# Last FFN of a four-layer block: routed rows that carry their weight, results added and stored by pairs, other PSUM banks, and fillers among transposes and router products

## The chip, the cores and the metric

One program runs on one core of a Trainium2 chip. The metric is the device time of one execution in microseconds (us); the kernel before has a median of 959.61 us over three runs. The five engines of the core have instruction streams of their own and meet at semaphores: PE (TensorE, matrix products), ACT (ScalarE), DVE (VectorE), POOL (GpSimd) and SP (SyncE, which here only issues DMAs). PE loads weights ahead (PEld) while a product runs. PE's clock is granted at one of two levels, 2.4 GHz (shown as 1.00) or 1.2 GHz (0.50).

## The reference

`x` has 8 batches of 128 rows of 256 numbers, so 1024 rows. Four layers follow each other, and each is `x = x + attention(layernorm(x), ctx)` and `x = x + ffn(layernorm(x))`. The change touches the FFNs of the last two layers, which are mixtures of experts. The last one (layer 3), cut to its core:

```python
logits = xf @ gate_w.T                       # 8 experts
probs = softmax(logits)
weights, indices = top_k(probs, 2)
weights = weights / weights.sum(-1)
combine = one_hot(indices, 8) weighted by weights
g, u = xf @ w_gate[e], xf @ w_up[e]          # 176 columns
out = sum_e combine[:, e] * ((silu(g) * u) @ w_down[e])
sh = silu(xf @ shw_gate) * (xf @ shw_up) @ shw_down      # 352 columns
out = out + sigmoid(xf @ shgate_w)[:, None] * sh
```

Layer 2 is alike, with 640 columns, a sigmoid router and two shared experts without a gate of their own.

## The kernel before

`build` runs eight sublayers one after another, each in a block of its own. Behind each block come `clear_and_free_semaphores` and a barrier over all engines. A last, small block stores `X` to the output with four DMAs of two batches each.

Both mixtures are built by `moe_ffn` (L2045 and before). It is called for layer 2 with `by_token=False` and `before=5`, and for layer 3 with `by_token=True` and `before=6`. `X` stays in SBUF all the time. The stage runs like this:

- **Front.** PE runs 14 fillers (`keep_busy`, L1102: a product of the identity with itself, of 128 columns, whose result nobody reads; the profile shows two instructions for each), then `turn_xn` transposes the normalised rows: for each of the two column halves `c`, one transpose for each of 8 batches (L1112). For `c == 0` each waits for its batch from DVE's layer norm (L113). ACT copies the four banks out (L1121). Then come the router products, two for each batch (L1715, 128 rows of weights against 8 or 9 columns; again two instructions each). DVE picks the two best experts of each row and computes their weights.
- **Shared pieces.** A piece `p` is a quarter of the rows (256) against one shared expert: `up` (L1728) for each chunk of 128 columns, ACT's Silu (L1843), DVE's product (`hidden`, L1949), `down` (L1742), and DVE's add into `X` (`add`, L1959). Layer 3 has 8 pieces of two chunks. Six of them run before the routed tiles and two behind them. Inside piece 0, behind its `up` products, PE counts ranks (`ranks`, L1751 and L1753), from which DVE works out to which slot each row goes (`slots`, L1914 to L1942).
- **Scatter.** In layer 3, POOL writes each of the 1024 rows twice (once for each chosen expert) into `named_rows` in HBM, with 16 indirect DMAs (L1674). A row of `named_rows` has 257 numbers: 256 of data, and the place in `token_results` where its result belongs. Between the first and second writing of a row POOL replaces this last number (L1670).
- **Routed tiles.** 23 tiles of 128 slots, each of one expert. SP loads a tile (L1625) into one of two buffers; POOL turns the place into an index (`place`, L1682); PE transposes (`turn_rows`, L1765), ACT copies (L1849), PE computes gate and up (`gate_up`, L1776), ACT Silu (L1863), DVE product (L1985), PE transposes (`turn_hidden`, L1786), DVE copies (L1989), PE computes the result (`down_tile`, L1795), ACT copies it (`copy_result`, L1855), and POOL scatters it to `token_results` (L1690). PE works on tile t+1 while the other engines serve tile t. Before the first tile PE waits for `x_done`, the adds of all six pieces.
- **End.** PE runs the last two shared pieces, behind a wait for all `y_ready`. When all results are written, SP gathers `token_results` with 8 DMAs of 256 KB (L1648), two for each pair of batches. DVE adds result times weight to `X`, one batch and one expert at a time (`routed_results`, L1977, 16 instructions of 256 columns), and last the piece 7 (L1959). Then come the block change and the four stores (L2439).

The eight PSUM banks in layer 3: `up` uses banks 0 to 3, `down` 4 to 7, `gate_up` 0, `turn_hidden` 3, `turn_rows` 5, `down_tile` 6 and 7, router and ranks 7.

Of the kernel before, what the change touches and what calls it, by code (L numbers as in the profile page):

```python
# [203 lines left out]
def l0_attention(nc, T, sem):  # L204
# [24 lines left out]
    with nc.Block() as block:  # L229

        @block.sync
        def _(sp):
# [5 lines left out]
            for g in range(2):  # L238
# [9 lines left out]
                         T.slot_zeros[:, 0:D + 1].unsqueeze(1).to_broadcast([P, SLOT_TILES, D + 1])).then_inc(slots_zeroed, 16)  # L248
# [856 lines left out]
def turn_xn(nc, pe, T, xn_ready, xn_turned, bank=0, source=None):  # L1105

    source = T.XN if source is None else source
    for c in range(DC):
        for b in range(B):
# [4 lines left out]
            if b % 4 == 3:  # L1114
                t.then_inc(xn_turned, 1)

# [391 lines left out]
def moe_ffn(nc, T, sem, name, shape, d_gate_up, d_down, d_router):  # L1508
# [12 lines left out]
    rows_in = [s("rows_in0"), s("rows_in1")]  # L1521
    n_y = 4 if shape.by_token else 2
# [38 lines left out]
    RESULT = weights[:, 0:2 * B * D].rearrange("p (k b d) -> p k b d", k=2, b=B)  # L1561

# [9 lines left out]
    if shape.by_token:  # L1572
        EXTENDED = take(B * (D + 1)).rearrange("p (b d) -> p b d", b=B)
# [3 lines left out]
        LOADED = take(2 * (D + 1)).rearrange("p (r d) -> p r d", r=2)  # L1577
        ROWS = LOADED[:, :, 0:D]
        PLACE = take(n_y, U32)
        Y = [take(D) for _ in range(n_y)]  # L1580
    GU = PS[:, 0:3, :].rearrange("p a n -> p (a n)")
    HT_PS = PS[:, 3:5, :].rearrange("p a n -> p (a n)")

    with nc.Block() as block:

        @block.sync
        def _(sp):
# [31 lines left out]
            def load_rows(t):  # L1619
                if t >= 2:  # L1620
                    sp.wait_ge(rows_turned, t - 1)
                if shape.by_token:
                    if t >= 2:
                        sp.wait_ge(place_ready, t - 1)
                    sp.dma_start(LOADED[:, t % 2, :], T.named_rows[t * P:(t + 1) * P, :]).then_inc(rows_in[t % 2], 16)  # L1625
# [852 lines left out]
```

## Time and profile before

| what | value |
|---|---|
| median of 3 runs | 959.61 us (956.67 to 965.28) |
| the profiled execution, its own time | 961.3 us |
| span of its instructions | 959.3 us |
| PE busy | 847.3 us, 88% of the span |
| DVE busy | 483.5 us, 50% |
| ACT busy | 299.7 us, 31% |
| POOL busy | 215.5 us, 22% |
| mean granted clock of PE | 0.948 |

The span goes from the first to the last instruction. All positions below are us from its start. The layer 2 FFN lies from about 438 to the layer 3 attention; the last FFN begins at 819.9 and ends with the span. A row of a timeline gives start, duration, engine, line, operation, its tiles, the number of instructions merged, and in brackets how long the engine was idle before and who released it.

### The profile page before, as it was taken

How to read it: one execution, taken by the hardware profiler on the slowest of the kernel's cores; microseconds unless marked ns; L12 is line 12 of the kernel's file. 1: busy time of each engine (PE TensorE's matmuls, PEld its weight loads, DVE VectorE, ACT ScalarE, POOL GpSimd, SP SyncE). 2: the span in 40 equal slices, each digit the busy share in tenths (PEclk: the TensorE clock that was granted, in tenths of full speed). 3: DMA queues.
4: the chain of work that ended last, by engine and by line, in shares of the span. 5: the costliest groups of instructions: out<-in, count | busy, mean ns of one | idle time of the engine just before them, and what ended most of it. 6: DMA issues, size and time to landing. Idle time of an engine off the chain costs nothing. (4 is left out here: it accounts for less than half of the span.)

```text
span 959.3 us, 15868 instructions
## 1 busy us (share of the span) xinstructions
PE 847.3 (88%) x6156; PEld 606.3 (63%) x6156; DVE 483.5 (50%) x1036; ACT 299.7 (31%) x479; POOL 215.5 (22%) x232
## 2 busy tenths in 40 slices
PE   4886767999999898998998999999998888898995
PEld 3773365444444776667886666666687566786764
DVE  4686886568883558345321222222226589442324
ACT  2244712335556135551111112112112332022330
POOL 1000001348879102000420000000050100253550
PEclk9999798679999999997999999999999999799998
DMA  7703217224200100006980111111032000632324
GB/s 238 236 7 102 80 39 186 67 52 137 62 3 2 56 1 1 3 3 224 392 313 5 35 38 33 39 39 33 23 89 66 1 2 2 193 103 79 110 89 137
DMA packets 63979, 79.65 MB, mean 83 GB/s; under 512 B 8787, under 2 KB 57155, under 8 KB 62627
## 3 DMA queue, kind: packets, MB, share of 16 engines
q1 hardware_dynamic: 58995, 68.08, 22.7%
q0 software_dynamic: 3408, 9.32, 2.8%
q10 hardware_dynamic: 1504, 1.25, 0.5%
q8 instruction: 51, 0.84, 0.4%
q14 instruction: 21, 0.17, 0.1%
HBM read 54.61 MB, written 23.61 MB: 82 GB/s over the span
## 5 line engine op out<-in xcount | busy, mean ns | idle before, releaser
L1776 PE MATMUL PS<-arena,XN 128*128 x368 | 134.0, 506 | 1.1 <-ACT XN L1849 1.1
L1728 PE MATMUL PS<-XNT,arena 128*128 128x256 f32 x448 | 103.4, 389 | 0.9 <-ACT CTX L1855 0.5
L1776 PEld LDWEIGHTS PS<-arena,XN 128*128 128x128 f32 x368 | 66.3, 190 | 51.7 <-issue 45.6
L981 DVE TENSOR_REDUCE arena<-PS 128x2 f32<-128x512 f32 x128 | 82.0, 685 | 29.8 <-PE PS L839 29.1
L1728 PEld LDWEIGHTS PS<-XNT,arena 128*128 128x128 f32 x448 | 87.0, 195 | 14.0 <-ACT CTX L1855 0.9
L1985 DVE TENSOR_TENSOR CTX<-CTX,PS 128x640 f32<-128x640 f32 (+1 forms) x46 | 26.7, 580 | 126.4 <-ACT CTX L1863 126.4
L948 ACT ACTIVATE arena<-PS 128x1024 f32<-128x1024 f32 x64 | 65.2, 1023 | 65.6 <-PE PS L861 60.9
L1102 PE MATMUL PS<-ident 128*128 128x128 f32 x546 | 72.1, 290 | 11.6 <-PEq L2434 10.9
L795 POOL TENSOR_TENSOR arena<-arena 128x1024 f32<-128x1024 f32 x32 | 75.1, 2353 | 29.9 <-PE PS L886 27.6
L1795 PE MATMUL PS<-arena,XN 128*128 x322 | 77.5, 380 | 1.6 <-DVE XN L1989 1.6
L1102 PEld LDWEIGHTS PS<-ident 128*128 128x128 f32 x546 | 69.4, 206 | 14.7 <-issue 13.0
L1949 DVE TENSOR_TENSOR arena<-CTX,PS 128x256 f32<-128x256 f32 x56 | 23.4, 421 | 99.2 <-ACT CTX L1843 99.2
L122 POOL TENSOR_TENSOR rstd<-vareps,minus_half 128x4 f32<-128x4 f32 x16 | 18.1, 1132 | 237.9 <-DVE vareps L109 237.9
L1863 ACT ACTIVATE CTX<-PS 128x640 f32<-128x640 f32 (+1 forms) x46 | 23.5, 510 | 129.2 <-PE PS L1776 129.2
L1795 PEld LDWEIGHTS PS<-arena,XN 128*128 128x128 f32 x322 | 57.7, 190 | 8.4 <-issue 2.1
L1704 POOL DMA_INDIRECT arena<-slot_results,arena x16 | 15.2, 949 | 211.4 <-DMA slot_results<-CTX 206.8
L839 PE MATMUL PS<-arena 73*128 73x256 bf16 x256 | 49.6, 304 | 10.2 <-DMA arena<-scr_q 5.2
L1843 ACT ACTIVATE CTX<-PS 128x256 f32<-128x256 f32 x56 | 21.3, 383 | 113.9 <-PE PS L1728 113.9
L1742 PE MATMUL PS<-arena 128*128 128x256 f32 x224 | 51.4, 381 | 3.7 <-DVE arena L1949 3.7
L1989 DVE COPY XN<-PS 128x640 f32<-128x640 f32 (+1 forms) x46 | 28.7, 625 | 44.9 <-PE PS L1786 44.9
L1742 PEld LDWEIGHTS PS<-arena 128*128 128x128 f32 x224 | 42.2, 190 | 11.0 <-DVE arena L1949 5.3
L876 PE MATMUL PS<-arena 128*32 128x256 f32 x512 | 44.4, 421 | 0.1
(305 smaller groups left out, 1319.5 us busy)
## 6 DMA issues: line engine op xcount, KB each, us to landing
arena<-in_l2f_gate_up SPq DMA_DIRECT2D x10, 1280.0 KB
arena<-in_l2f_down SPq DMA_DIRECT2D x10, 640.0 KB
scr_k<-arena SPq DMA_DIRECT2D x24, 192.0 KB, 2.5
arena<-scr_k SPq DMA_DIRECT2D x8, 576.0 KB
arena<-scr_q SPq DMA_DIRECT2D x24, 192.0 KB
arena<-in_l3f_gate_up SPq DMA_DIRECT2D x10, 352.0 KB
named_rows<-arena SPq DMA_DIRECT2D x1, 2955.5 KB, 27.4
arena<-named_rows SPq DMA_DIRECT2D x23, 128.5 KB, 2.1
```

What stands on the lines that cost most here:

```text
L795: nc.gpsimd.tensor_tensor(ES[:, q % 2, :, :], E[:, first, :, :], E[:, first + 1, :, :], ALU.add).then_inc(sum_ready, 1)
L839: t = nc.tensor.matmul(PS[:, n % 2, tc * POS:(tc + 1) * POS], QS[b % BUFS][0:MAX_ROW, k, tc * P:(tc + 1) * P], KS[b % BUFS][0:MAX_ROW, k, ...
L876: t = nc.tensor.matmul(PS[32 * j:32 * j + 32, 6 + b % 2, 0:POS], VZ[b * PC + c][:, g * P + 32 * j:g * P + 32 * j + 32], E[:, n % 4, j, :], ...
L948: nc.scalar.activation(E[:, n % 4, :, :].rearrange("p (a b) t -> p a (b t)", a=2), PS[:, 2 + 2 * (n % 2):4 + 2 * (n % 2), :], ACT.Exp, sca ...
L981: nc.vector.tensor_reduce(MX[:, b, PC * k:PC * k + PC], PS[:, (RING * (2 * b + k // HH) + k % HH) % 2, :].rearrange("p (c s) -> p c s", c=PC),
L1102: nc.tensor.matmul(T.PS[:, bank, 0:P], T.ident[:, :], T.ident[:, :], start=True, stop=True)
L1728: t = nc.tensor.matmul(PS[:, n % 4, half * QUARTER:(half + 1) * QUARTER], WSGU[p // 4][:, c, half * cols + starts[k]:half * cols + starts[ ...
L1742: t = nc.tensor.matmul(PS[:, 4 + p % 4, b * D:(b + 1) * D], HT[p % 2][:, k, b * S:(b + 1) * S], WSD[p // 4][:, k, :], start=(k == 0), stop ...
L1776: i = nc.tensor.matmul(GU[:, lo:hi], ROWST[:, t % 2, c, :], WGU[:, bass.ds(expert[t], 1), c, lo:hi], start=(c == 0), stop=(c == DC - 1))
L1795: i = nc.tensor.matmul(PS[:, 6 + t % 2, 0:D], GHT[:, t % 2, k, :], WD[:, bass.ds(expert[t], 1), k, :], start=(k == 0), stop=(k == chunks - 1))
L1985: nc.vector.tensor_tensor(GH[:, t % 2, :], GH[:, t % 2, :], GU[:, cols:2 * cols], ALU.mult).then_inc(gh_ready, 1)
L1989: nc.vector.tensor_copy(GHT[:, t % 2].rearrange("p k n -> p (k n)"), HT_PS[:, 0:chunks * P]).then_inc(ghT_ready, 1)
```

## The change

1. **Fillers, in both mixtures.** `turn_xn` gets `busy_bank=7`: one filler behind each of the eight transposes with `c == 0`. Five fillers stand behind the transposes, ahead of the wait for the last ACT copy, and one filler stands ahead of the router products of every odd batch (four). That is 17 fillers in each mixture.
2. **A row carries its weight.** `named_rows` has 258 numbers in a row, the last one the routing weight. DVE writes it for the first expert; POOL writes it for the second (one more copy in each half, and one more wait that covers both). ACT's `copy_result` multiplies by it (`scale` is the column `LOADED[:, t % 4, D + 1]`).
3. **Four row buffers in place of two.** SP's load of tile t (t from 4 on) waits for the turning and the place of tile t-4, and newly for `y_ready`, t-3: ACT's copy of the result of tile t-4, which still reads the weight.
4. **Other banks in layer 3.** `up` 0 to 2 (three, not four), `down` 3 and 4 (two, not four), `gate_up` 5, `turn_hidden` 6, `turn_rows` 7, `down_tile` 3 and 4. The wait for the six pieces' adds moves from ahead of the first `turn_rows` to the first two `down_tile`; the wait for all `y_ready` moves from ahead of piece 6 to its `down`.
5. **End.** The results of a pair of batches lie together in `token_results` (table `token_ids`), so SP gathers with 4 DMAs of 512 KB. DVE adds with 8 instructions of 512 columns without a weight (`routed_pair`). Three pairs are added ahead of the last piece's add, one behind it. SP stores each pair when its last add is done, inside the block. The small block at the end is gone.

```diff
-def turn_xn(nc, pe, T, xn_ready, xn_turned, bank=0, source=None):
+def turn_xn(nc, pe, T, xn_ready, xn_turned, bank=0, source=None, busy_bank=None):
...
+            if c == 0 and busy_bank is not None:
+                keep_busy(nc, T, busy_bank, 1)
...
             def load_rows(t):
-                if t >= 2:
-                    sp.wait_ge(rows_turned, t - 1)
+                if t >= n_rows:
+                    sp.wait_ge(rows_turned, t - n_rows + 1)
                 if shape.by_token:
-                    if t >= 2:
-                        sp.wait_ge(place_ready, t - 1)
+                    if t >= n_rows:
+                        sp.wait_ge(place_ready, t - n_rows + 1)
+                        sp.wait_ge(y_ready, t - n_rows + 1)
...
             for g in range(B // 2):
-                for k in range(2):
-                    first = SLOT_TILES * P + k * N + 2 * g * S
-                    sp.dma_start(RESULT[:, k, 2 * g:2 * g + 2, :],
-                                 T.token_results[first:first + 2 * S, :].rearrange("(b p) d -> p b d", b=2)).then_inc(gathered[g], 16)
+                first = SLOT_TILES * P + 4 * g * S
+                sp.dma_start(PAIRED[:, 2 * g:2 * g + 2].rearrange("p b k d -> p (b k) d"),
+                             T.token_results[first:first + 4 * S, :].rearrange("(j p) d -> p j d", j=4)).then_inc(gathered[g], 16)
+            for g in range(B // 2):
+                sp.wait_ge(final_ready, g + 1)
+                sp.dma_start(T.out[2 * g:2 * g + 2].rearrange("b p d -> p b d"), X[:, 2 * g:2 * g + 2, :]).then_inc(T.out_stored, 16)
+            sp.wait_ge(T.out_stored, 16 * (B // 2))
...
                             pool.wait_ge(first_scattered[half], 16 * B // 2)
-                            nc.gpsimd.tensor_copy(EXTENDED[:, half * B // 2:(half + 1) * B // 2, D],
-                                                  IDS[:, 1, half * B // 2:(half + 1) * B // 2]).then_inc(ids_set, 1)
-                            pool.wait_ge(ids_set, 2 + half)
+                            some = slice(half * B // 2, (half + 1) * B // 2)
+                            nc.gpsimd.tensor_copy(EXTENDED[:, some, D], IDS[:, 1, some]).then_inc(ids_set, 1)
+                            nc.gpsimd.tensor_copy(EXTENDED[:, some, D + 1], R.weight[:, 1, some]).then_inc(ids_set, 1)
+                            pool.wait_ge(ids_set, 3 + 2 * half)
...
-            turn_xn(nc, pe, T, xn_ready, xn_turned, source=XROWS)
+            turn_xn(nc, pe, T, xn_ready, xn_turned, source=XROWS, busy_bank=7)
+            keep_busy(nc, T, 7, 5)
             pe.wait_ge(xnT_ready, 4)
             pe.wait_ge(router_in, 16)
             for b in range(B):
+                if b % 2:
+                    keep_busy(nc, T, 6, 1)
...
+                if shape.by_token:
+                    nc.scalar.activation(Y[t % n_y], PS[:, y_bank(t), 0:D], ACT.Copy, scale=LOADED[:, t % n_rows, D + 1:D + 2]).then_inc(y_ready, 1)
+                    return
...
+                steps.mark(nc.vector.tensor_copy(EXTENDED[:, :, D + 1], R.weight[:, 0, :]))
...
+            def routed_pair(g):
+                dve.wait_ge(gathered[g], 16)
+                pair = slice(2 * g, 2 * g + 2)
+                steps.mark(nc.vector.tensor_tensor(X[:, pair, :], X[:, pair, :], PAIRED[:, pair, 0, :], ALU.add))
+                steps.settle()
+                nc.vector.tensor_tensor(X[:, pair, :], X[:, pair, :], PAIRED[:, pair, 1, :], ALU.add).then_inc(final_ready, 1)
...
+            if shape.by_token:
+                for g in range(B // 2 - 1):
+                    routed_pair(g)
+                add(pieces - 1)
+                dve.wait_ge(x_done, 2 * pieces)
+                routed_pair(B // 2 - 1)
+                return
```

## Rows read from the trace of the kernel before

**Rows 1.** Page, part 1: busy time, share of the span, instructions.
```profile
PE 847.3 (88%) x6156; PEld 606.3 (63%) x6156; DVE 483.5 (50%) x1036; ACT 299.7 (31%) x479; POOL 215.5 (22%) x232
```

**Rows 2.** Windows: busy per engine, then PEclk, DMA share, GB/s, at both router stretches.
```profile
447.00:450.00 3.00, 3.00 (x29) 3.00 (x28) 0.00 (x0) 0.00 (x0) 0.00 (x0) 1.00 1.05 405
450.00:453.50 3.50, 3.50 (x12) 2.88 (x13) 2.43 (x10) 1.54 (x2) 0.00 (x0) 0.57 1.06 382
...
826.00:829.50 3.50, 2.86 (x12) 2.15 (x11) 0.62 (x2) 1.97 (x4) 0.00 (x0) 0.50 1.03 334
829.50:836.40 6.90, 6.86 (x33) 6.86 (x33) 0.00 (x0) 0.00 (x0) 0.00 (x0) 0.50 1.08 326
836.40:839.70 3.30, 3.30 (x9) 2.67 (x10) 2.71 (x13) 0.00 (x0) 0.00 (x0) 0.51 1.09 323
839.70:841.50 1.80, 1.80 (x10) 1.59 (x9) 1.32 (x10) 1.05 (x3) 0.00 (x0) 1.00 1.09 330
```

**Rows 3.** Timeline of PE, front of layer 2's FFN.
```profile
437.95 6.09 PE L1102 MATMUL PS<-ident 128*128 128x128 f32 x28 [1.60 <-PEq L2434]
443.88 2.03 PE L1112 MATMUL PS<-ident,XN 128*128 128x128 f32 x16
446.70 3.74 PE L1715 MATMUL PS<-arena,XNT 128*128 128x8 f32 x32 [0.79 <-ACT XNT L1121]
450.30 10.57 PE L1728 MATMUL PS<-XNT,arena 128*128 128x256 f32 x40
```

**Rows 4.** Timeline, front of the last FFN, PE, DVE and POOL.
```profile
823.78 2.83 DVE L113 TENSOR_SCALAR arena<-X,mv,rstd 128x256 f32<-128x256 f32 x8
...
825.71 3.15 PE L1112 MATMUL PS<-ident,arena 128*128 128x128 f32 x12 [0.16 <-DVE arena L113]
829.54 7.00 PE L1715 MATMUL PS<-arena,XNT 128*128 128x9 f32 x32 [0.69 <-ACT XNT L1121]
836.39 5.29 PE L1728 MATMUL PS<-XNT,arena 128*128 128x256 f32 x16
...
843.63 0.23 DVE L1914 COPY arena<-PS 128x72 f32<-128x72 f32 x1 [0.32 <-PE PS L1753]
...
857.90 0.20 POOL L1670 COPY arena<-arena 128x4 f32<-128x4 f32 x1
```

**Rows 5.** Timeline, from the last shared piece before the tiles to the first tile.
```profile
870.55 2.00 PE L1742 MATMUL PS<-arena 128*128 128x256 f32 x8 [0.93 <-DVE arena L1949]
872.35 0.64 POOL L1682 TENSOR_SCALAR arena<-arena 128x1 uint32<-128x1 f32 x2 [3.94 <-DMA arena<-named_rows]
...
873.52 0.44 PE L1765 MATMUL PS<-ident,arena 128*128 128x128 f32 x2 [0.97 <-DVE X L1959]
```

**Rows 6.** Timeline in the routed tiles: copy of result 1, turning of tile 5.
```profile
882.05 0.38 ACT L1855 ACTIVATE arena<-PS 128x256 f32<-128x256 f32 x1 [0.48 <-PE PS L1795]
...
885.75 0.38 PE L1765 MATMUL PS<-ident,arena 128*128 128x128 f32 x2
```

**Rows 7.** Line L1625, the 23 row loads: from issue to landing.
```profile
DMA to landing us min/median/max: 2.0/2.1/3.5
```

**Rows 8.** Timeline of the end, all engines.
```profile
932.78 1.13 PE L1795 MATMUL PS<-arena,XN 128*128 x4 [0.62 <-DVE XN L1989]
934.38 5.45 PE L1728 MATMUL PS<-XNT,arena 128*128 128x256 f32 x24 [0.47 <-ACT arena L1855]
937.75 3.96 SPq L1648 DMA_DIRECT2D arena<-token_results  x8
943.74 0.42 DVE L1949 TENSOR_TENSOR arena<-CTX,PS 128x256 f32<-128x256 f32 x1 [2.97 <-ACT CTX L1843]
944.08 0.87 DVE L1959 SCALAR_TENSOR_TENSOR X<-PS,arena,X 128x256 f32<-128x256 f32 x2
944.99 7.30 DVE L1977 SCALAR_TENSOR_TENSOR X<-arena,X 128x256 f32<-128x256 f32 x16
946.06 2.84 PE L1102 MATMUL PS<-ident 128*128 128x128 f32 x24
952.32 0.88 DVE L1959 SCALAR_TENSOR_TENSOR X<-PS,arena,X 128x256 f32<-128x256 f32 x2
954.42 1.97 SPq L2439 DMA_DIRECT2D out_x<-X  x4
```

**Rows 9.** Line L2439, the 4 stores of 256 KB: from issue to landing.
```profile
DMA to landing us min/median/max: 2.2/2.6/3.0
```

**Rows 10.** Groups by line and form: busy us, mean ns of one, idle before.
```profile
L1213 DVE TENSOR_TENSOR X<-X,PS 128x512 f32<-128x512 f32 x4 | 2.8, 689 | 8.9 <-PE PS L1182 8.9
L1398 ACT ACTIVATE arena<-PS,arena 128x512 f32<-128x512 f32 x8 | 4.8, 688 | 5.6 <-PE PS L1301 5.6
L1378 ACT ACTIVATE arena<-PS 128x512 f32<-128x512 f32 x4 | 2.4, 598 | 2.5 <-PE PS L1267 2.5
```

More of the change, by code:

```diff
@@ L1520, in moe_ffn @@
     up_mm, silu_ready, h_ready, down_mm, x_done = map(s, ("up_mm", "silu", "h", "down_mm", "x"))
-    rows_in = [s("rows_in0"), s("rows_in1")]
-    n_y = 4 if shape.by_token else 2
+    n_y = n_rows = 4 if shape.by_token else 2
+    rows_in = [s(f"rows_in{n}") for n in range(n_rows)]
+    final_ready = s("final")
     written = [s(f"written{n}") for n in range(n_y)]
@@ L1561, in moe_ffn @@
     RESULT = weights[:, 0:2 * B * D].rearrange("p (k b d) -> p k b d", k=2, b=B)
+    PAIRED = weights[:, 0:2 * B * D].rearrange("p (b k d) -> p b k d", k=2, b=B)
     lower = T.CTX[:, :, :].rearrange("p b d -> p (b d)")
@@ L1572, in moe_ffn @@
     if shape.by_token:
-        EXTENDED = take(B * (D + 1)).rearrange("p (b d) -> p b d", b=B)
+        EXTENDED = take(B * (D + 2)).rearrange("p (b d) -> p b d", b=B)
         XROWS = EXTENDED[:, :, 0:D]
@@ L1737, in down @@
                     pe.wait_ge(slots_ready, 1)
-                if p >= 4:
-                    pe.wait_ge(x_done, 2 * (p - 3))
+                if p >= down_banks:
+                    pe.wait_ge(x_done, 2 * (p - down_banks + 1))
+                if shape.by_token and p >= before:
+                    pe.wait_ge(y_ready, SLOT_TILES)
                 for b in range(2):
                     for k in range(chunks):
-                        t = nc.tensor.matmul(PS[:, 4 + p % 4, b * D:(b + 1) * D], HT[p % 2][:, k, b * S:(b + 1) * S],
+                        t = nc.tensor.matmul(PS[:, down_bank(p), b * D:(b + 1) * D], HT[p % 2][:, k, b * S:(b + 1) * S],
                                              WSD[p // 4][:, k, :], start=(k == 0), stop=(k == chunks - 1))
@@ L1809, in _ @@
             shared_pieces(0, before)
-            pe.wait_ge(x_done, 2 * before)
+            if not shape.by_token:
+                pe.wait_ge(x_done, 2 * before)
             pe.wait_ge(experts_in, LOADS * EXPERTS)
@@ L1823, in _ @@
             down_tile(SLOT_TILES - 1)
-            pe.wait_ge(y_ready, SLOT_TILES)
+            if not shape.by_token:
+                pe.wait_ge(y_ready, SLOT_TILES)
             shared_pieces(before, pieces)
@@ L1842, in shared_pieces @@
                         act.wait_ge(h_ready, n - 1)
-                    nc.scalar.activation(SILU[:, n % 2, :], PS[:, n % 4, 0:QUARTER], ACT.Silu).then_inc(silu_ready, 1)
+                    nc.scalar.activation(SILU[:, n % 2, :], PS[:, up_bank(n), 0:QUARTER], ACT.Silu).then_inc(silu_ready, 1)
             def copy_rows(t):
@@ L1854, in copy_result @@
                     act.wait_ge(written[t % n_y], 16 * (t // n_y))
-                nc.scalar.activation(Y[t % n_y], PS[:, 6 + t % 2, 0:D], ACT.Copy).then_inc(y_ready, 1)
+                if shape.by_token:
+                    nc.scalar.activation(Y[t % n_y], PS[:, y_bank(t), 0:D], ACT.Copy, scale=LOADED[:, t % n_rows, D + 1:D + 2]).then_inc(y_ready, 1)
+                    return
+                nc.scalar.activation(Y[t % n_y], PS[:, y_bank(t), 0:D], ACT.Copy).then_inc(y_ready, 1)
             shared_pieces(0, before)
@@ L2298, in more_tensors @@
     T.slot_results = T.scratch("slot_results", [SLOT_TILES * P, D], F32)
[L2299 removed]
+    T.named_rows = T.scratch("named_rows", [SLOT_TILES * P, D + 2], F32)
     T.token_results = T.scratch("token_results", [SLOT_TILES * P + 2 * N, D], F32)
@@ L2434, in build @@
             nc.all_engine_barrier()
-        with nc.Block() as block:
-            @block.sync
-            def _(sp):
-                for b in range(0, B, 2):
-                    sp.dma_start(out[b:b + 2].rearrange("b p d -> p b d"), T.X[:, b:b + 2, :]).then_inc(stored, 16)
-                sp.wait_ge(stored, 16 * (B // 2))
 def decay_masks():
```

53 lines of the change are left out of this document (32 added, 21 removed).

## The prediction

> **What bounds the kernel now.** I read the page first: PE is busy 88% of the span and no other engine more than 50% [rows 1]. Then I read the timelines of the three places that the change touches. In layer 2's FFN and in the routed tiles PE runs nearly without a gap, so a filler that PE can't put into a gap is paid in full. The front of the last FFN has two paths of nearly the same length: PE's own pieces, which end at 872.5, and the path router, top two, ranks, slots, scatter, row load, whose first tile is there at 872.35 [rows 5]. The end is a chain over several engines: last tile, last pieces on PE, adds on DVE, block change, stores [rows 8]. The windows show PE's clock: it stands at 0.50 from 826 to 839.7, through half of the transposes, the whole router and the first `up` products; in layer 2 it is full through the transposes and the router and falls only behind it, until 453.5 [rows 2].
>
> **Prices on PE.** One filler takes 2.84/12 = 0.237 us at full clock [rows 8] and 6.09/14 = 0.435 us at half [rows 3]. A transpose takes 2.03/16 = 0.127 us at full [rows 3], 3.15/12 = 0.26 us where most ran at half [rows 4]. The router takes 3.60 us from start to start at full (446.70 to 450.30) [rows 3], 6.85 us at half [rows 4].
>
> **Layer 2, fillers.** PE comes late to the transposes there (its 14 fillers end at 443.9, all rows are ready), so the eight fillers are paid in full: 443.88 + 8 x 0.237 + 2.03 = 447.8. Five more end at 449.0, behind the last ACT copy. They cover the idle 0.79 us, but the router starts at 449.0, not 446.70: +2.3 us. Four fillers inside it: +0.95 us. Sum +3.25 us, on an engine with no slack behind. What can come back is the half clock behind the router: 40 `up` instructions take 10.40 us there (450.30 to 460.70). At 0.216 us each, which is 3.45/16 at full clock for the same product, that is 8.65 us; so up to 1.75 us. This term lies between +1.5 and +3.25 us.
>
> **Layer 3, front.** Here the transposes wait for DVE's rows, 2.83/8 = 0.354 us apart [rows 4]. A transpose and a filler take 0.364 us at full clock, so the eight fillers fit almost free: 824.25 + 2.9 = 827.15, the other eight transposes to 828.2, five fillers to 829.4. The router would start where it does now (829.54). If the clock stays full it ends at 829.4 + 3.6 + 0.95 = 833.95, not 836.39: -2.45 us. The 16 `up` instructions then take 3.45 us and not 5.3 us, and PE, which then waits a little for the top two, is 3.2 us ahead behind the ranks. DVE's slots come 2.5 us earlier: 2.45 from the router, 0.32 of waiting for PE that goes [rows 4], less 0.2 for DVE's new copy of the weights. POOL's two new copies at 0.2 us each, in front of a wait, cost about 0.5 us in a row of scatters with no slack [rows 4]. So the first tile lands at 872.35 - 2.5 + 0.5 = 870.35. The wait for the adds is gone from its front; today it holds the turning until 873.52 though the tile is there at 872.35 and PE is free at 872.5 [rows 5]. The first tile gains 873.5 - 870.35 = 3.2 us. PE, ready at 869.3, waits for the tile.
>
> **Does the clock hold?** Nothing in the trace shows fillers at this density. In layer 3 it fell although fillers ran until 823.3, then four or five transposes with gaps; in layer 2 it held over 16 transposes back to back and fell 4 us into the bare router [rows 2, 3]. Transposes and fillers end to end look like the case in which it held. A router with one filler in about 1.1 us is nearer to the bare one than to dense work. I take it that the clock holds to somewhere in the router, then falls for about 3 us as in layer 2 today, which costs 1.5 us in each stage. Then layer 2 pays +3.25 us (it has that dip already), and in layer 3 both paths lose 1.5 us or less: slots 1.7 us earlier, tile at 872.35 - 1.7 + 0.5 = 871.15, gain 873.5 - 871.15 = 2.3 us.
>
> The Trainium skill (TensorE: Matmul & The Clock Gate, section on the clock gate) says that the gate follows how busy TensorE has been, that idleness lowers the clock and sustained work restores it. By it the router, which has no gap, would keep or regain full speed once the idle 0.8 us is filled, and the sum would be that of the rival "holds" below. The trace here speaks against it: PE was busy 6.86 of 6.90 us from 829.5 to 836.4 and stayed at 0.50 all the time [rows 2].
>
> **Row buffers and tiles.** The period of a tile is 2.49 us, all of it PE. ACT's scaled copy costs about 0.09 us more (688 against 598 ns for 512 columns with and without a column of scales [rows 10]); ACT waits over 1 us in each tile, so nothing. The new wait on `y_ready` is what could hurt: tile 5 may be loaded when result 1 is copied, 882.43 + 0.09, and is turned at 885.75 [rows 6]. That leaves 3.2 us for a load that takes 2.1 us in the median and 3.5 at most [rows 7]. I take 0; the bound is 0.3 us for each of 19 tiles. If it is late, PE's turning is next. Fewer banks for `up` and `down`: two `up` of 1.73 us lie between the use of a bank and its reuse, and Silu and product need about 1 us; 0. The 258th number of a row: 0.4% more bytes in a load that is not late; 0.
>
> **End.** PE needs no wait for the last result copy: pieces start at about 933.8, not 934.38 (-0.6) [rows 8]. DVE's last `hidden` ends at 943.55, the add of piece 6 at 944.45. The gathers start 0.1 us later (scaled copy), and 2 MB must cross all the same, so the last lands at about 945.5 as now; the issue of four is shorter. No pair waits, since each comes later: a pair is two instructions of 0.69 us [rows 10], less the overlap, about 1.4 us. Three pairs end at 948.65, the add of piece 7 at 949.55, the fourth pair at 951.0; now it is 953.2. So -2.2 us, of which 1.6 us is 16 x 0.456 = 7.3 us against 8 x 0.7. Behind DVE's last instruction 6.1 us pass now: 1.2 us block change, 4.5 us for four stores in a row, 0.4 us. After, three of the stores lie under the adds, and one alone needs 2.2 to 3.0 us, 2.6 in the median [rows 9]; then semaphores and barrier, which the trace only shows as part of the 1.2 us: between 0.4 and 1.6 us, I take 1.2. 951.0 + 0.1 + 2.6 + 1.1 = 954.8, against 959.3: -4.5 us (-3.7 to -5.5).
>
> **Sum.** +3.25 - 2.3 - 4.5 = -3.55 us: a span of 955.75 against 959.3. The profiled execution took 961.3 us, so its like takes 957.75. The median of the runs is 959.61, 1.7 us below it; from there I forecast 956.1 us.
>
> **Rivals.**
> - *The clock holds throughout* (the page's reading). Layer 2 +1.5, layer 3 -3.2, end -4.5: -6.2 us, 953.4. For it: fillers in every gap. Against: the bare router at 0.50 [rows 2]. Chance 0.25.
> - *Slower: the clock still falls at 826 in layer 3.* Then fillers cost 0.435 us. From 826.05: four pairs of transpose and filler 2.8, eight transposes 2.2, five fillers 2.2, router with fillers 6.85 + 1.75: 841.8, not 836.4, +5.4 us. The scatter path is the longer one, +0.2 and +0.5: the tile lands at 878.4, not turned before; +4.9 against 873.5. With +3.25 and -4.5: +3.65 us, 963.3. It decides if the clock is at 0.50 before the router starts. For it: 2.7 us of light work was enough at 826. Against: the gaps are filled now. Chance 0.12.
> - *Row loads come late.* Up to 19 x 0.3 = 5.7 us on top: 961.8. For it: the longest landing, 3.5 us. Against: the median. Chance 0.05.
> - *The end isn't shortened*, because the last stores and the block's end stay in a row: -2.2 of the -4.5 only: 958.4. Chance 0.05.
>
> My forecast has 0.53. Its own range, with the end between -3.7 and -5.5 and the runs' own spread of some 3 us about their median, is 953 to 960. For 8 in 10 I go down to the clock that holds with the better end, 951.5, and up to 961.5. The measurement can tell about 1%, 9.6 us. Faster than 950.0 needs the first rival and luck beside it: 0.09. Slower than 969.2: 0.03. Within: 0.88.
>
> **What would show it.** In layer 2: the router starts 2.3 us later after the transposes' start, and PE's time from 443.88 to the first `up` grows by 3.25 us. In layer 3: PEclk 1.00 up to the router, router with fillers at about 4.5 us if it holds, a dip of some 3 us near its end; the first turning released by the row load, not by DVE. Tiles still 2.49 us apart, without waits on `named_rows`. Eight adds of 0.69 us, the last store issued right behind the last add, and the span ending about 4 us behind that add. I am wrong if the clock is at 0.50 through the router, if the tiles' period grows, or if layer 2 doesn't pay for its fillers.

## The result, and the profile after

The changed kernel takes 954.38 us in the median of its runs on one core (943.68 to 970.38, 20 runs), the kernel before 957.53 us beside it (20 runs). The ratio is 0.9932 [0.9904, 0.996], which is 6.5 us faster (3.8 to 9.2). The ratio compares fast runs alone, and without the three longest of the changed kernel's 20 (959.5 to 970.4 us); the medians of all 20 lie 3.15 us apart and their means 5.7 us. The forecast was 3.55 us. The measured time lies within the 953 to 960 us that the forecast gave as its own range.

The profiled execution took 955.9 us with a span of 953.5 us, against 961.3 and 959.3 before. Both spans are cut at the same marks. "Start" is the first layer-norm instruction of an FFN stage.

| us | before | after | |
|---|---|---|---|
| up to layer 2's FFN | 437.95 | 439.80 | +1.85, same code |
| layer 2: start to first transpose | 5.93 | 5.91 | |
| first transpose to router | 2.82 | 4.65 | +1.83 |
| router to first `up` | 3.60 | 4.38 | +0.78 |
| first `up` to ranks | 10.40 | 8.72 | -1.68 |
| ranks to layer 3's attention | 276.10 | 276.10 | 0 |
| layer 3's attention | 83.12 | 82.13 | -0.99, same code |
| last FFN: start to ranks | 21.59 | 20.43 | -1.16 |
| ranks to first turning | 32.00 | 31.01 | -0.99 |
| tiles | 59.26 | 59.25 | 0 |
| last tile to DVE's last add | 20.42 | 17.78 | -2.64 |
| DVE's last add to the end | 6.10 | 3.34 | -2.76 |

The last row is good to 0.05 us, since the span is known to 0.1 us. The stretches that the change touches sum to -6.6 us: +0.9 in layer 2's FFN, -2.15 in the last front, -5.4 at the end. The two stretches of unchanged code move by +1.85 and -0.99 us; that is how far two executions of the same instructions can lie apart.

Page of the changed kernel, part 1, beside [rows 1]:

```profile
PE 847.8 (89%) x6224; PEld 610.3 (64%) x6224; DVE 481.7 (51%) x1029; ACT 301.5 (32%) x479; POOL 215.7 (23%) x234
```

PE executes 68 more instructions (34 fillers, two each) and is as busy as before in a shorter span; DVE has seven instructions fewer.

Layer 2's front, PE's timeline, beside [rows 3]:

```profile
445.71 0.27 PE L1112 MATMUL PS<-ident,XN 128*128 128x128 f32 x1
...
448.37 1.04 PE L1112 MATMUL PS<-ident,XN 128*128 128x128 f32 x8
449.24 1.28 PE L1102 MATMUL PS<-ident 128*128 128x128 f32 x10
450.36 0.51 PE L1739 MATMUL PS<-arena,XNT 128*128 128x8 f32 x4
...
454.74 8.88 PE L1752 MATMUL PS<-XNT,arena 128*128 128x256 f32 x40
463.46 0.34 PE L1777 MATMUL PS<-arena 128*128 128x72 f32 x2
```

Eight pairs of transpose and filler take 2.66 us (445.71 to 448.37), five fillers 1.12 us (449.24 to 450.36). The router starts at 450.36 and the first `up` at 454.74. The 40 `up` instructions take 8.72 us; before, they took 10.40 us.

Windows of the same stretch (busy time of PE, PEld, DVE, ACT, POOL, then granted clock, DMA share, GB/s), beside the first two of [rows 2]:

```profile
445.70:450.40 4.70, 4.70 (x46) 4.70 (x44) 0.79 (x3) 2.28 (x4) 0.00 (x0) 1.00 1.03 388
450.40:454.70 4.30, 4.30 (x42) 4.30 (x40) 0.00 (x0) 0.00 (x0) 0.00 (x0) 1.00 1.05 389
454.70:463.50 8.80, 8.80 (x43) 7.77 (x43) 6.10 (x28) 3.07 (x6) 0.00 (x0) 1.00 1.04 393
```

The clock stays at 1.00 (2.4 GHz) from the transposes to the ranks; the 0.57 of 450 to 453.5 has no counterpart.

The front of the last FFN, PE's timeline and three windows, beside [rows 4] and [rows 2]:

```profile
826.01 0.33 PE L1112 MATMUL PS<-ident,arena 128*128 128x128 f32 x1 [0.96 <-DVE arena L113]
...
829.73 1.28 PE L1102 MATMUL PS<-ident 128*128 128x128 f32 x10
830.84 0.51 PE L1739 MATMUL PS<-arena,XNT 128*128 128x9 f32 x4
...
835.82 6.46 PE L1752 MATMUL PS<-XNT,arena 128*128 128x256 f32 x16
842.12 0.34 PE L1777 MATMUL PS<-arena 128*128 128x72 f32 x2
```

```profile
830.80:835.80 5.00, 5.00 (x42) 5.00 (x42) 0.00 (x0) 0.00 (x0) 0.00 (x0) 0.88 1.09 323
835.80:842.10 6.30, 6.30 (x17) 5.11 (x18) 4.40 (x25) 1.98 (x4) 0.00 (x0) 0.55 1.08 324
```

The router takes 4.98 us and not 6.85: the clock holds until 834.6 and then stands at 0.50 (1.2 GHz) for 6.8 us. The dip has moved behind the router, onto the `up` products, which take 6.30 us and not 5.13.

The first tile, beside [rows 5]:

```profile
870.96 1.76 SPq L1642 DMA_DIRECT2D arena<-named_rows  x4
871.15 2.00 PE L1768 MATMUL PS<-arena 128*128 128x256 f32 x8 [0.93 <-DVE arena L1983]
...
873.13 0.41 PE L1791 MATMUL PS<-ident,arena 128*128 128x128 f32 x2
873.17 0.65 POOL L1703 TENSOR_SCALAR arena<-arena 128x1 uint32<-128x1 f32 x2 [3.95 <-DMA arena<-named_rows]
873.19 0.88 DVE L1993 SCALAR_TENSOR_TENSOR X<-PS,arena,X 128x256 f32<-128x256 f32 x2 [1.31 <-PE PS L1768]
```

The turning (L1791) starts at 873.13, right behind the last shared piece; the row load lands at the same time (POOL, which waits for it alone, starts at 873.17). DVE's adds, which released it before, start after it.

The end, beside [rows 8] and [rows 9]:

```profile
932.38 1.13 PE L1823 MATMUL PS<-arena,XN 128*128 x4 [0.62 <-DVE XN L2030]
933.35 5.34 PE L1752 MATMUL PS<-XNT,arena 128*128 128x256 f32 x24
937.32 2.02 SPq L1664 DMA_DIRECT2D arena<-token_results  x4
...
942.94 0.87 DVE L1993 SCALAR_TENSOR_TENSOR X<-PS,arena,X 128x256 f32<-128x256 f32 x2
943.84 0.69 DVE L2008 TENSOR_TENSOR X<-X,arena 128x512 f32<-128x512 f32 x1
...
945.29 5.26 SPq L1668 DMA_DIRECT2D out_x<-X  x4
...
947.83 0.87 DVE L1993 SCALAR_TENSOR_TENSOR X<-PS,arena,X 128x256 f32<-128x256 f32 x2
948.74 0.69 DVE L2008 TENSOR_TENSOR X<-X,arena 128x512 f32<-128x512 f32 x1
949.47 0.69 DVE L2010 TENSOR_TENSOR X<-X,arena 128x512 f32<-128x512 f32 x1
```

The pieces start 0.97 us after the last `down` of the tiles, not 1.60. Three pairs take 3.99 us (943.84 to 947.83), the fourth ends at 950.16. Three stores go out under these adds. No store is issued together with another now, and for all four the view by line shows:

```profile
DMA to landing us min/median/max: 2.1/2.1/2.1
```

### The profile page after: what moved, and what is told of

It is laid out like the page before. It is cut to its first block and busy times, and to the rows that moved or that the text cites. A ratio compares the mean times of both kernels' runs of the same rounds, so it can differ in the third digit from the quotient of the medians.

```text
span 953.5 us, 15983 instructions
## 1 busy us (share of the span) xinstructions
PE 847.8 (89%) x6224; PEld 610.3 (64%) x6224; DVE 481.7 (51%) x1029; ACT 301.5 (32%) x479; POOL 215.7 (23%) x234
## 5 line engine op out<-in xcount | busy, mean ns | idle before, releaser
L1102 PE MATMUL PS<-ident 128*128 128x128 f32 x614 | 84.2, 290 | 11.6 <-PEq L2483 10.9
L1102 PEld LDWEIGHTS PS<-ident 128*128 128x128 f32 x614 | 79.3, 205 | 14.7 <-issue 13.0
```

The lines of the kernel that those rows point to most:

```text
L1102: nc.tensor.matmul(T.PS[:, bank, 0:P], T.ident[:, :], T.ident[:, :], start=True, stop=True)
```

## The experiments

Theory going in: the end gives some 5 us whatever the clock does; the fillers' worth is the clock and differs by stage and by execution. Rivals: fillers in layer 2 cost over 3 us; all of the gain is at the end; or the order inside the last front decides. The table holds every profile, cut as above: layer 2's FFN from start to ranks; the last FFN from start to the first turning, with the router and ranks-to-turning inside it; last tile to DVE's last add; the rest. A "dip" below is a stretch behind the first transpose of an FFN in which PE's granted clock is 0.50.

| profile | layer 2 | router | last front | ranks to turning | to last add | rest |
|---|---|---|---|---|---|---|
| before | 22.75 | 6.85 | 53.59 | 32.00 | 20.42 | 6.10 |
| stores_inside | 22.73 | 6.84 | 53.60 | 32.01 | 20.92 | 3.31 |
| no_fillers | 24.35 | 5.91 | 52.17 | 31.33 | 17.78 | 3.30 |
| fillers_only | 25.08 | 4.82 | 50.83 | 32.01 | 20.42 | 6.10 |
| after | 23.66 | 4.98 | 51.44 | 31.01 | 17.78 | 3.34 |
| after_again | 23.66 | 4.39 | 50.98 | 31.83 | 17.78 | 3.35 |
| wait_adds | 24.27 | 4.38 | 49.95 | 32.10 | 17.77 | 3.25 |
| small_adds | 24.99 | 4.86 | 49.81 | 31.02 | 18.82 | 3.33 |
| l3_fillers | 22.72 | 4.76 | 49.93 | 31.04 | 17.77 | 3.27 |
| l3_again | 22.72 | 4.39 | 49.82 | 31.96 | 17.77 | 3.26 |
| dense_l3 | 26.01 | 6.27 | 52.61 | 31.19 | 17.78 | 3.28 |
| turn_only | 24.40 | 3.49 | 49.26 | 31.07 | 17.77 | 3.34 |
| router_only | 24.34 | 4.54 | 49.48 | 31.04 | 17.78 | 3.32 |
| pool_pair | 26.02 | 4.75 | 50.25 | 31.34 | 18.12 | 3.33 |

**The two halves.** no_fillers is the changed kernel without any of the new fillers:

```diff
-            turn_xn(nc, pe, T, xn_ready, xn_turned, source=XROWS, busy_bank=7)
-            keep_busy(nc, T, 7, 5)
+            turn_xn(nc, pe, T, xn_ready, xn_turned, source=XROWS)
...
-                if b % 2:
-                    keep_busy(nc, T, 6, 1)
```

> The changed kernel without any of its fillers; everything else as changed. Theory (the fillers fix the clock at both routers): in layer 2 the stretch from the first transpose to the ranks is 16.8 us as before (17.75 with fillers), with PEclk at 0.50 for about 3 us behind the router; in layer 3 the clock is at 0.50 through the router, which takes 6.9 us from start to start, and the first tile is turned some 52.5 us behind the stage's start (53.6 before, 51.4 after the change), since only the wait for the adds is gone. The end is as in the changed kernel: 3.3 us from DVE's last add to the end. In all about 1 us slower than the changed kernel in layer 3, 0.9 us faster in layer 2: the total within 1 us of the changed kernel, 5 to 6 us faster than before. Rival (the fillers have nothing to do with the clock, its dips come and go by chance): no stretch at 0.50 at the layer 3 router or an equally long one in the changed kernel, and this kernel 2 to 4 us faster than the changed one.

Measured: 0.9948 [0.9914, 0.9982], 5.0 us faster than before. fillers_only is the kernel before with those lines put in, and nothing else:

> The kernel before with the 17 fillers in each mixture and nothing else. Theory: layer 2's stretch from the first transpose to the ranks 17.7 us (16.8 before), PEclk 1.00 through it; layer 3's first tile is turned when the adds are done, 1.2 us earlier than before relative to the stage's start (52.4 against 53.6). Together 0 to 1 us: same as before, ratio 0.999 to 1.002. Rival (a filler is paid in full and the dip stays): layer 2 +2.6 us, layer 3 -1 us, ratio 1.002 to 1.003, with a dip behind the router of layer 2 as before.

Measured: 0.9989 [0.9956, 1.0023], -1.1 us and not to be told from nothing. The two sum to -6.1 us, the whole change is -6.5, each good to some 3 us: most of the gain has nothing to do with fillers. In layer 2 neither theory held. no_fillers took 19.5 us from the first transpose to the ranks, not 16.8, with 6.8 us at 0.50 and not 3. fillers_only took 19.4 us, not 17.7, because the dip behind the router is there in spite of the fillers:

```profile
445.62 10.57 PE L1733 MATMUL PS<-XNT,arena 128*128 128x256 f32 x40
446.00:450.00 4.00, 4.00 (x13) 3.21 (x12) 3.23 (x15) 1.92 (x3) 0.00 (x0) 0.57 1.03 396
```

That is 2.6 us more than the 16.8 us of the kernel before, which is what its rival had said. Windows of no_fillers, layer 2's and the last FFN's front (the second begins 3.7 us ahead of the stage):

```profile
440.00:454.50 14.50, 13.56 (x67) 11.59 (x67) 5.81 (x27) 4.09 (x7) 0.50 (x1) 0.76 1.02 382
814.30:838.50 24.20, 20.57 (x100) 17.93 (x100) 12.92 (x58) 3.98 (x8) 5.45 (x7) 0.72 0.68 201
```

Between the last front's start and its ranks the clock is at 0.50 for 13.2 to 13.7 us in the three profiles without fillers (before, stores_inside, no_fillers), and for 3.4 to 9.8 us in the eleven others. Layer 2's FFN takes 22.72 to 26.02 us in the nine profiles whose code has no new filler there (mean 24.00), and 23.66 to 25.08 in the five that have them (mean 24.33). So the fillers there cost 0.3 us, not 3.25, within a spread of 3.3 us, and [rows 3] shows the lucky end of that spread.

These stretches include the 14 old fillers, whose clock also differs from one execution to the next (4.3 to 6.1 us from start to first transpose). Cut from the first transpose to the ranks, the fillers' work on the clock is plainer:

| first transpose to ranks | without new fillers | with them |
|---|---|---|
| layer 2, us | 16.8 to 21.5, mean 18.7 (nine) | 17.8 to 19.4, mean 18.8 (five) |
| layer 2, at 0.50 | 3.4 to 10.2 us | none in after and after_again, 3.4 us in fillers_only, wait_adds and small_adds |
| last FFN, at 0.50 | 13.7, 13.7 and 10.2 us | 0 to 6.8 us (eleven) |

In layer 2 the fillers shorten the dips and cost about as much as that gives back. (Without pool_pair, whose profiled execution is among its kernel's longest, the mean without fillers is 18.4 us, and they cost 0.4.)

**Fillers in the last FFN only.** l3_fillers guards each new filler by `shape.by_token`; l3_again is the same code once more.

```diff
+            turn_xn(nc, pe, T, xn_ready, xn_turned, source=XROWS, busy_bank=7 if shape.by_token else None)
+            if shape.by_token:
+                keep_busy(nc, T, 7, 5)
...
+                if b % 2 and shape.by_token:
```

> The changed kernel with fillers in layer 3 only. Theory: layer 2's FFN as before (16.8 us from the first transpose to the ranks, a dip behind the router), so 0.9 us faster than the changed kernel; the last FFN as changed (first tile 51.4 us behind the stage's start, end 5.4 us shorter than before). Ratio to before about 0.992. Rival (fillers in layer 2 are needed, the dip without them is longer than the one seen): layer 2's stretch longer than 17.75 us and no gain over the changed kernel.

> The changed kernel with fillers in layer 3 only, again, beside the one with the third pair on POOL. Theory: ratio to before 0.990 to 0.993; layer 2 22.7 to 24.4 us from the layer norm's start to the ranks, layer 3's first tile 49.8 to 51.4 us. Rival (the first run of it was luck of the clock): ratio 0.994 or more, and a layer 2 stretch above 24.5 us.

Measured: 0.9918 [0.988, 0.9956] and 0.9949 [0.9921, 0.9978]. The second lies outside the 0.990 to 0.993 expected of it, though its layer 2 took 22.72 us, again the lucky end. Both are faster than before; the changed kernel's 0.9932 lies between them. That layer 2's fillers hurt isn't shown. after_again is the changed kernel unchanged:

> The changed kernel again, for a third or fourth look at its clock. Theory: layer 2 23.7 us from the layer norm's start to the ranks, or 25.1 with one dip; layer 3 51 us or less to the first turning with at most 7 us at 0.50; last tile's product to last add 17.8, last add to end 3.3. Rival (the fillers don't act on the clock): a look with 10 us or more at 0.50 in layer 3's front.

Its layer 2 is again 23.66 us without a dip, and its last router takes 4.39 us where the first profile had 4.98. It took 949.75 us, one execution.

**The end.** stores_inside is the kernel before with the stores moved into the block:

```diff
+            for g in range(B // 2):
+                sp.wait_ge(final_ready, g + 1 if g < B // 2 - 1 else B // 2)
...
+                sp.dma_start(T.out[2 * g:2 * g + 2].rearrange("b p d -> p b d"), X[:, 2 * g:2 * g + 2, :]).then_inc(T.out_stored, 16)
...
+                    if shape.by_token:
+                        dve.sem_inc(final_ready, 1)
```

> The kernel before with one edit: the four output stores are issued inside the last FFN's block, each when its pair of batches is added, the last one behind the add of piece 7; gathers and the 16 adds with weights stay. Theory (most of what the end gained is the stores and the block change that no longer follow each other): from DVE's last add to the end of the span 3.3 us in place of 6.1, so 2.8 us faster, ratio 0.997; the adds' own 20.4 us from the last tile's product to the last add unchanged. Rival (the gain is in the shorter adds, the block change costs the same wherever it stands): 4.9 us or more from the last add to the end, at most 1.2 us faster.

Measured: 0.9975 [0.994, 1.001]. The rest behind DVE's last add is 3.31 us, not 6.10. But the adds end 0.5 us later:

```profile
946.17 7.63 DVE L1984 SCALAR_TENSOR_TENSOR X<-arena,X 128x256 f32<-128x256 f32 x16
948.06 7.29 SPq L1655 DMA_DIRECT2D out_x<-X  x4
954.02 0.87 DVE L1966 SCALAR_TENSOR_TENSOR X<-PS,arena,X 128x256 f32<-128x256 f32 x2 [0.22 <-DVE X L1984]
```

The 16 adds take 7.63 us against 7.30 [rows 8], and 0.22 us of waiting stands behind them. The separate increments cost that: the trace has DVE idle for 0.15 us at each of them, and for 0.04 us between two pairs without one. Net -2.3 us. The run's own -2.4 us [-5.7, +1.0] allows this and doesn't prove it; the 3.31 us of the trace does. small_adds is the changed kernel with each pair added in four instructions of 256 columns:

```diff
-                steps.mark(nc.vector.tensor_tensor(X[:, pair, :], X[:, pair, :], PAIRED[:, pair, 0, :], ALU.add))
+                for b in (2 * g, 2 * g + 1):
+                    steps.mark(nc.vector.tensor_tensor(X[:, b, :], X[:, b, :], PAIRED[:, b, 0, :], ALU.add))
```

> The changed kernel with each pair's adds made as four instructions of 256 columns in place of two of 512. Theory (DVE's adds are the chain of the end): 16 x 0.39 to 0.45 us plus waits in place of 8 x 0.69, so 18.8 to 19.3 us from the last tile's product to DVE's last add, against 17.8. Rival (the gathers or PE's last pieces set the end): 17.8 us as before.

Measured: the last add comes 18.82 us behind the last tile, not 17.78: +1.04 us (950.28 us, one execution). Its first pair:

```profile
937.51 0.76 DVE L2009 TENSOR_TENSOR X<-X,arena 128x256 f32<-128x256 f32 x2
938.31 0.43 DVE L2011 TENSOR_TENSOR X<-X,arena 128x256 f32<-128x256 f32 x1
938.77 0.43 DVE L2013 TENSOR_TENSOR X<-X,arena 128x256 f32<-128x256 f32 x1
```

A pair takes 1.60 us in four instructions (937.51 to 939.11) and 1.33 us in two (3.99/3). So DVE's part of the end comes apart into 0.63 us of earlier pieces, 1.04 us of wider adds, and about 0.9 us of adds that no longer multiply (four of 1.60 are 6.4 us, 16 before took 7.30): 2.6 us, of 2.64 in the table.

**The wait for the adds.** wait_adds keeps it in the last FFN:

```diff
-            if not shape.by_token:
-                pe.wait_ge(x_done, 2 * before)
+            pe.wait_ge(x_done, 2 * before)
```

> The changed kernel with PE's wait for the adds of all six pieces back in front of the first turning. Theory: this wait was a stall of its own, so the stretch from the ranks to the first turning is 32.0 us again (31.0 in the changed kernel), 1.0 us more. Rival (the front's gain is all from the clock, the wait was hidden behind the row load): 31.0 to 31.2 us. It is also another look at both routers with fillers: between the layer norm's start and the ranks in layer 2 I expect 23.7 us if the clock holds (it did in one of two), 25.1 if it falls once; in layer 3 between 3 and 7 us at 0.50 from the transposes to the ranks, against 10 to 14 without fillers.

Measured: ranks to first turning 32.10 us (954.04 us, one execution); eight of the ten profiles without the wait have 31.01 to 31.34. But the two others, after_again and l3_again, have 31.83 and 31.96. The timelines around the first turning (L1791 or L1792), of wait_adds and then of l3_again, tell why:

```profile
869.04 2.00 PE L1768 MATMUL PS<-arena 128*128 128x256 f32 x8 [0.93 <-DVE arena L1982]
...
871.87 0.65 POOL L1703 TENSOR_SCALAR arena<-arena 128x1 uint32<-128x1 f32 x2 [4.07 <-DMA arena<-named_rows]
872.00 0.44 PE L1791 MATMUL PS<-ident,arena 128*128 128x128 f32 x2 [0.97 <-DVE X L1992]
```

```profile
870.46 2.00 PE L1769 MATMUL PS<-arena 128*128 128x256 f32 x8 [0.93 <-DVE arena L1984]
...
873.28 0.41 PE L1792 MATMUL PS<-ident,arena 128*128 128x128 f32 x2 [0.82 <-DMA arena<-named_rows]
```

With the wait, PE stands 0.97 us behind its last shared piece. Without it, in a profile whose clock was full from the router to the ranks (as in wait_adds), PE stands 0.82 us for the row load instead. So the wait costs 1.0 us where PE's own pieces are the longer path and 0.1 us where the scatters are. Whole fronts with alike clocks say the same. With a dip of 3.4 us in the router, fillers_only (with the wait) takes 50.83 us, small_adds and l3_fillers (without) 49.81 and 49.93. With no dip there, wait_adds takes 49.95 us and l3_again 49.82. So the +1.0 us of this run against the changed kernel sets two different clocks beside each other, and where the clock stays full only 0.1 us of it is the wait.

**How the fillers must lie.** dense_l3 puts a filler ahead of each of the eight batches of router products in the last FFN:

```diff
-                if b % 2:
+                if shape.by_token:
                     keep_busy(nc, T, 6, 1)
```

> Fillers in layer 3 only, and there one ahead of the router products of each batch (eight, not four); no fillers in layer 2. Theory (the clock still falls behind a router whose fillers are too thin): no stretch at 0.50 from the router to the ranks, router 5.7 us from start to start (4.8 with four fillers), the up products behind it 3.5 us plus the wait for the top two, and the first tile 49.5 to 50.5 us behind the stage's start each time, against 49.9 to 51.4; ratio to before 0.990 to 0.992. Rival (the dip has nothing to do with the router's density): dips of 3 to 7 us as before, and the first tile 0.9 us later than with four fillers, ratio 0.993.

Measured: 0.993 [0.9891, 0.9969], and the dip didn't go away. The router took 6.27 us, the front 52.61. Its window:

```profile
819.40:836.20 16.80, 16.80 (x108) 15.82 (x108) 6.29 (x30) 3.85 (x7) 0.70 (x2) 0.80 1.00 300
```

PE was busy in all of the 16.80 us, and the granted clock was still 0.80 in the mean. It fell at 828.0, inside the router, behind 8.6 us without a gap, and came back at 834.9 with PE as busy as before:

```profile
819.40:828.00 8.60, 8.60 (x80) 8.60 (x80) 2.01 (x6) 2.28 (x4) 0.70 (x2) 1.00 0.93 277
828.00:834.90 6.90, 6.90 (x24) 6.08 (x24) 3.36 (x19) 0.29 (x2) 0.00 (x0) 0.51 1.08 322
```

turn_only keeps the thirteen fillers at the transposes, router_only the four in the router:

```diff
+            turn_xn(nc, pe, T, xn_ready, xn_turned, source=XROWS, busy_bank=7 if shape.by_token else None)
+            if shape.by_token:
+                keep_busy(nc, T, 7, 5)
...
-                if b % 2:
-                    keep_busy(nc, T, 6, 1)
```

> The changed kernel with fillers in layer 3 only, and there only the eight among the transposes and the five behind them; none among the router products. Theory (each of the two groups covers its own stretch): the clock holds to the router's start and falls in it or behind it for 7 us or more; router 3.6 us from start to start where the clock is full; the first tile 50.5 to 52 us behind the stage's start. Rival (the router's four fillers are useless): dips of 3.4 to 6.8 us as with all fillers and the first tile at 49.0 to 50.5 us, 0.8 us earlier than with them.

> As before, but only the four fillers among the router products of layer 3; none among or behind the transposes. Theory: the clock falls during the transposes or at the router's start as in the kernel before, and stays at 0.50 for 10 to 14 us; fillers at half clock cost 0.43 us each, so the router takes 6.9 + 1.7 us and the first tile comes 53 to 54 us behind the stage's start, later than without any filler (52.2). Rival (the router's fillers are what matters): at most 7 us at 0.50 and the first tile at 50 to 51.4 us.

Measured, one execution each: fronts of 49.26 and 49.48 us (944.85 and 948.28 us), no worse than with both groups, and 3.4 us at 0.50 behind the first transpose in each. turn_only's bare router ran at full clock:

```profile
823.08 3.64 PE L1738 MATMUL PS<-arena,XNT 128*128 128x9 f32 x32
826.57 5.39 PE L1751 MATMUL PS<-XNT,arena 128*128 128x256 f32 x16
```

The same 32 products took 7.00 us before [rows 4] and 6.07 in no_fillers. That both groups are needed, which I had expected, fell. Which placement is best isn't settled: profiles of one kernel differ by as much.

**Row loads and GpSimd.** dense_l3 also answered a question that it wasn't built for. Its tiles took 61.03 us, where the others have 59.08 to 59.25. PE's waits there, and the line of the row loads:

```profile
PE PS L1792 <- DMA arena<-named_rows: 1.4, 2, 0.8
```

```profile
DMA to landing us min/median/max: 1.9/2.1/4.1
```

Two turnings waited 1.4 us in all, and the longest landing was 4.1 us; the longest of the other profiles with the new wait were 2.3 to 3.0 us. The tiles of that profile are 1.8 us longer. The rival "row loads come late" is real, but came in one profile of ten. pool_pair takes l3_fillers, gives it six row buffers, and lets GpSimd add the third pair:

```diff
+    n_y, n_rows = (4, 6) if shape.by_token else (2, 2)
...
+                nc.gpsimd.tensor_tensor(X[:, 4:6, :], X[:, 4:6, :], PAIRED[:, 4:6, 0, :], ALU.add).then_inc(pool_added, 1)
+                pool.wait_ge(pool_added, 1)
+                nc.gpsimd.tensor_tensor(X[:, 4:6, :], X[:, 4:6, :], PAIRED[:, 4:6, 1, :], ALU.add).then_inc(pool_final, 1)
```

> Fillers in layer 3 only; six row buffers in place of four, so that a load waits for the result of the tile six before it; and POOL adds the third pair of batches while DVE adds the others. Theory (DVE's adds are the chain of the end; a late row load is what cost one look 1.9 us in the tiles): from the last tile's product to DVE's last add 16.4 to 16.5 us in place of 17.8, the end 3.3 us behind it, tiles 59.1 to 59.2 us with no period over 2.6 us, so 1.3 us faster than with fillers in layer 3 alone, ratio to before 0.989 to 0.991. Rival (POOL and DVE hinder each other on X in SBUF, or POOL's adds end last): DVE's adds of 0.69 us grow to over 0.8, or the last store waits for POOL, and the end isn't shorter than 21.1 us from the last tile's product.

Measured: 0.9927 [0.9888, 0.9966]. The tiles took 59.14 us. The last add came 18.12 us behind the last tile, later than without GpSimd's help:

```profile
944.91 0.69 DVE L2014 TENSOR_TENSOR X<-X,arena 128x512 f32<-128x512 f32 x1
945.42 1.14 POOL L1717 TENSOR_TENSOR X<-X,arena 128x512 f32<-128x512 f32 x1 [8.61 <-DMA arena<-token_results]
945.64 1.47 DVE L2016 TENSOR_TENSOR X<-X,arena 128x512 f32<-128x512 f32 x1
946.63 1.42 POOL L1719 TENSOR_TENSOR X<-X,arena 128x512 f32<-128x512 f32 x1
947.03 1.57 DVE L2014 TENSOR_TENSOR X<-X,arena 128x512 f32<-128x512 f32 x1
948.64 0.69 DVE L2016 TENSOR_TENSOR X<-X,arena 128x512 f32<-128x512 f32 x1
```

DVE's adds take 1.47 and 1.57 us beside GpSimd's and 0.69 us before and behind them. The Trainium skill (SBUF — State Buffer, section on who interferes with whom) says that VectorE and GpSimd share a pair of ports which one of them holds at a time, also where VectorE reads two operands from SBUF while GpSimd reads there. The trace agrees, in that DVE's adds stretch only beside GpSimd's.

## Why the prediction was off, and where it was right

**Layer 2, fillers: the step that failed.** Forecast +3.25 us; +0.91 between the two profiles, +0.3 in the means of all profiles. Two things are in it. The price was a little high: the prediction took 0.237 us a filler from 2.84/12 and 0.127 us a transpose from 2.03/16, which count the end of the pipeline once each; a pair takes 2.66/8 = 0.33 us, five fillers 0.22 us each, and the term from the first transpose to the first `up` came to +1.83 + 0.78 = +2.61 us. That is the whole term where the dip stays, as fillers_only shows (+2.6 us). The larger part is "layer 2 pays +3.25 us (it has that dip already)". The prediction had 1.75 us as what could come back and set it to nothing, because it took the router with four fillers to be like the bare one. In the two profiles of the changed kernel the dip is gone, and 1.68 us come back; in the three others with the same layer 2 it is there, and nothing comes back. So whether this term is +0.9 or +2.6 us differs from one execution to the next, and the two profiles of the changed kernel drew the better one. What made the step weak is that it took one profile for the stage's price: the same code took 16.8 to 21.5 us from first transpose to ranks, and five of the nine profiles without new fillers lost 1.9 us or more to longer dips than the one of [rows 2].

**Clock.** "Holds to somewhere in the router, then falls for about 3 us" was right in its place for the last FFN (834.6, inside the router) and wrong in its length, 6.8 us. Of the eight profiles with all seventeen fillers there, four have the forecast's dip (3.4 us, beginning in the router), one has 6.8 us and three have none, so this step was right about as often as not. For layer 2 the rival "holds" came true in two profiles of five. One reading was wrong: the prediction has the clock of layer 2 fall "4 us into the bare router", but that router ran through at 1.00, and the clock fell at 450.6, in the `up` products behind it. The slower rival, a clock at 0.50 before the router starts, came in none of the eleven profiles with fillers in the last FFN; the 6.27 us of dense_l3's router are eight fillers and a fall 3.7 us into it. What decides between these isn't found here. The Trainium skill (TensorE: Matmul & The Clock Gate, section on the clock gate) has idleness lower the clock and sustained work restore it; in dense_l3 it fell with PE busy in 8.60 of 8.60 us and stayed down for 6.9 us with PE busy in 6.90 of 6.90, which doesn't fit that.

**Last front.** Forecast -2.3 us, -2.15 in the profiles, of which 1.16 come ahead of the ranks (fillers) and 0.99 behind them (the wait). Over all profiles fillers and the missing wait together are worth 3.2 us: 53.6 in the two with neither, 50.40 in the mean of the nine with fillers and without the wait. "Both paths of nearly the same length" was right, and so was "PE waits for the tile" where the clock allowed it (0.7 and 0.8 us in after_again and l3_again); in the profile of the changed kernel the tile and PE's last piece were ready together.

**Tiles.** Forecast 0, -0.01 us. The 2.49 us period, the scaled copy, the banks and the 258th number cost nothing that shows. The wait on `y_ready` cost nothing in nine profiles of the ten with four row buffers.

**End.** Forecast -4.5 us, -5.4 measured, at the far bound of -5.5. DVE's last add came 2.64 us earlier and not 2.2: three pairs took 3.99 us, not 4.2, the fourth 1.42, and the first pair started 11.46 us behind the last tile's product, where the forecast's own marks give 11.67. The pieces started 0.63 us earlier, as forecast. Behind the add 3.34 us remain and not 3.8, because a lone store landed in 2.1 us, not the 2.6 that four at once needed [rows 9].

**Sum.** Between the two profiles the forecast missed by 3.1 us: 2.3 in layer 2, 0.9 at the end, 0.15 back in the front. That the forecast time, 956.1 us, lies only 1.7 us from the measured 954.38 is in part luck: it started from 959.61, the median of three runs, where twenty give 957.53. The end is carried by runs of its own: stores_inside and small_adds, and no_fillers with 17.78 and 3.30 us. The fillers' sum is a mean of profiles; the timed run of the fillers alone, -1.1 us [-4.2, +2.2], allows it and doesn't prove it. The means (-5.4, -3.2, +0.3) come to -8.3 us; with the changed kernel's own two fronts, 51.44 and 50.98, it is 2.4 and not 3.2 and the sum -7.5. Both lie inside the measured 3.8 to 9.2, above 6.5. What sets the clock's dips from one execution to the next stays open.

## What to carry to other kernels

Move the last stores into the block that makes their data and issue them pair by pair: here that took 2.8 us off the tail, and wide adds without a multiply another 1.9 us. A profile is one draw of TensorE's clock: before a stage's dip is priced, or its absence, read the same code in several profiles, since here one stage differed by 3.3 us between profiles of the same code, while the tiles repeated within 0.2 us (but for one late load). Fillers in gaps that already wait for another engine are worth trying, but their gain has to be read over many profiles.

## What the runs showed of the hardware

- A busy PE doesn't hold the clock up: in dense_l3 it fell behind 8.60 us busy of 8.60 and stood at 0.50 for 6.9 us with PE busy in all of them. A bare router ran at 1.00 in turn_only (3.64 us) and at 0.50 before (7.00 us).
- Fillers shortened the dips in both stages, but not in every execution: last FFN 10.2 to 13.7 us at 0.50 without them and 0 to 6.8 with, layer 2 3.4 to 10.2 us without and 0 or 3.4 with (from first transpose to ranks, 14 profiles).
- VectorE's 512-column add in SBUF takes 0.69 us alone, and 1.47 and 1.57 us beside GpSimd's adds of the same size (1.14 and 1.42 us). What GpSimd's take alone no run shows.
- A row load of 129 KB lands 2.0 to 2.1 us after its issue in the median of every run; one of dense_l3's 23 took 4.1 us, and PE waited twice, 1.4 us in all.
- An increment as an instruction of its own behind an add isn't free: four of them in stores_inside made the adds' stretch 0.5 us longer.
